# Stores of finished units ahead of two weight loads on SyncE's queue, in a residual matmul with a quantised weight

## The chip, the cores and the metric

The kernel runs on one core of one Trainium2 chip. The metric is the device time of one execution in microseconds (us), lower is better. Times are medians of several runs of the same kernel. The profiled execution is one more run, and its rows come from the hardware profiler.

## The reference, cut to what matters

```
x: (128, 64, 1024) float32, i.e. 8192 rows of 1024; weight: (1024, 1024); lora_A: (64, 1024); lora_B: (1024, 64)
lora_delta = lora_B @ lora_A * 0.5
cb         = codebook / max(|codebook|)                      # 128 entries
scale      = exp(scale_log)                                  # one per row and group of 128 columns
normalized = (weight + lora_delta) / scale
idx        = searchsorted((cb[:-1] + cb[1:]) / 2, normalized)
w          = (cb[idx] - normalized) + normalized
out        = x + x @ (w * scale + lora_delta).T
```

## The kernel before, in words

The weight is worked on in eight tiles (OT = 8) of 128 output rows, and the rows of x in 32 groups (NG) of 256. The identity is added to the weight, so that the product gives x + x @ w.T. Every matmul is done as three passes of rounded parts: high times high, low times high and high times low (`w_hi`, `w_lo`, `x_hi`, `x_lo`).

Until about 174 us two things run beside each other.

The weight stage makes tile after tile. SyncE loads tile t into one of three places of `w_raw` (`load_w`, L269 to L272). TensorE makes the delta of the tile in `p_delta` (`make_delta`, L881) and ScalarE copies it to `delta` (`copy_delta`, L717). VectorE adds it to the tile (`add_delta`, L494) and normalises it (`normalize`, L500); this is done for tile t + 1 in the middle of tile t. Then a chain of steps picks the codebook's value: for each piece k ScalarE makes a mask (`masks`, L745) and VectorE writes a value where the mask is set (`pick`, L535), eight fixed pieces and one or more in a loop (`masks_rest`, L755; `pick_rest`, L546). When all pieces are done, GpSimd finishes the tile (`finish`: L381, L383, L385, L390, L393) and leaves it in `w_eff`. The add at L383 raises the semaphore `q_back`; from then on the tile's place in `w_raw` is free. For the last tile VectorE does the same steps (L575 to L586). TensorE turns the finished tile (`turn_w`, L898, into `p_turn`), ScalarE rounds it to `w_hi` (`hi_of_w`, L721), and VectorE stores the difference in `w_lo` (`lo_of_w`, L524).

The units use the finished columns. A unit is 128 rows of x by 256 output columns: 24 matmuls (L913) that add up in one of three places of `acc`. Four groups of x are kept in SBUF, so that there are 8 row tiles (RT) and 4 blocks of columns (NB), 32 units in all; units 0 to 7 need weight tiles 0 and 1, units 8 to 15 also tiles 2 and 3, and so on. TensorE's order is fixed: `turns_at = {3: 2, 7: 3, 11: 4, 15: 5, 20: 6, 23: 7}` says after which unit which tile (counted from 0) is turned, `deltas_at` the same for the deltas. Unit u may start when unit u - 3 has been copied out of `acc` (`pe.wait_ge(y_ready, u - 2)`), and the first unit of a block when the block's `w_lo` is there.

ScalarE copies unit u from `acc` to one of four places of `y_out` (`put_unit`, L727), at points between its masks that are written out by hand:

```
                act.wait_ge(sums_done, u + 1)
                if u >= 4:
                    act.wait_ge(unit_gone[u % 4], 16 * (u // 4))
                act.copy(y_unit(u), acc_unit(u)).then_inc(y_ready, 1)
```

```
            puts_at = {3: {7: 0, 9: 1}, 4: {2: 2, 4: 3, 6: 4, 7: 5, 9: 6}, 5: {2: 7, 6: 8, 9: 9},
```

The outer number of `puts_at` is the tile, the inner one the piece behind which the unit is copied. From unit 4 on the copy needs the store of unit u - 4 to have landed (`unit_gone`).

SyncE issues all these loads and stores in one order: a load of a tile from t = 3 on waits for `q_back` of tile t - 3, a store (`store_units`, L278 to L282) for `y_ready` of its unit. Whatever is queued behind a waiting instruction stays with it.

After 174 us the rest of the first groups of x is summed up, VectorE combines quarters of the weight (`t_f`), and the remaining 26 groups of x are multiplied with seven instead of eight products of quarters each, in a loop of the same instructions.

Of the kernel before, what the change touches and what calls it, by code (L numbers as in the profile page):

```python
# [34 lines left out]
def cond_residual_kernel(nc, x, codebook, weight, scale_log, lora_a, lora_b, out):  # L35
# [33 lines left out]
    with ExitStack() as ctx:  # L69
# [145 lines left out]
        def y_unit(u):  # L215
            return y_out[:, 0, u % 4 * OB:(u % 4 + 1) * OB]
# [40 lines left out]
        @block.sync  # L257
        def _(sp):
            def load_early(g):
                dst = x_raw[:, 1] if g % 2 else x_even[:]  # L260
                for a in range(Q):
                    sp.dma_start(dst[32 * a:32 * a + 32], xg[g, a]).then_inc(x_in[g % 2], 16)

            def load_x(g, slot):
                for a in range(Q):
                    src = xg[g, a] if isinstance(g, int) else xg[bass.ds(g, 1), a].rearrange("g j b k -> (g j) b k")
                    sp.dma_start(x_raw[32 * a:32 * a + 32, slot], src).then_inc(x_in[slot], 16)

            def load_w(t):  # L269
                if t >= 3:  # L270
                    sp.wait_ge(q_back, t - 2)
                sp.dma_start(w_raw[:, t % 3], wt[t]).then_inc(w_in[t % 3], 16)  # L272

            def next_x(g):
                sp.wait_ge(xt_ready, g - 1)
                load_x(g, g % 2)

            def store_units(first, last):  # L278
                for u in range(first, last):
                    sp.wait_ge(y_ready, u + 1)  # L280
                    t, b = u % RT, u // RT
                    sp.dma_start(og[t][:, b * OB:(b + 1) * OB], y_unit(u)).then_inc(unit_gone[u % 4], 16)  # L282

            sp.dma_start(b_sb, lb).then_inc(b_in, 16)
            sp.dma_start(a_sb[:], lora_a).then_inc(a_in, 16)
            load_w(0)
            load_early(0)
            load_w(1)
            load_early(1)
            load_w(2)  # L290
            sp.wait_ge(xt_ready, 1)
            load_early(2)
            load_w(3)
            sp.wait_ge(xt_ready, 2)
            load_early(3)
            load_w(4)
            load_w(5)
            load_w(6)
            store_units(0, 4)
            load_w(7)  # L300
            store_units(4, 7)
            store_units(7, 16)
            sp.wait_ge(delta_made, OT)
            next_x(RES)
            next_x(RES + 1)
            store_units(16, UNITS - 4)
            next_x(RES + STD)
            store_units(UNITS - 4, UNITS)
            next_x(RES + STD + 1)

            for t in range(2 * STD):
                sp.wait_ge(y_ready, UNITS + t + 1)
                sp.dma_start(og[RT + t], y_out[:, t % 2]).then_inc(y_gone[t % 2], 16)

            def turn(n, last):
                for i in range(2):
                    if not last:
                        sp.wait_ge(turned, n * 4 + 2 * i + 2)
                        load_x(n * 2 + (RES + STD + i + 2), i)
                    for h, wants in ((1, 4), (0, 6)):  # L320
                        row = n * 4 + (2 * (RES + STD + i) + h)
                        dst = og[row] if isinstance(n, int) else og[bass.ds(row, 1)].rearrange("t p o -> (t p) o")
                        if h == 0:
                            sp.wait_ge(c11_copied, n * 2 + (i + 1))
                            sp.nop(nofuse=True)
                        sp.wait_ge(merged, n * 12 + (6 * i + wants))
                        sp.dma_start(dst, y_out[:, h]).then_inc(y_gone[h], 16)

            turns = SG // 2
            with sp.Fori(0, turns - 1) as n:  # L330
                turn(n, False)
            turn(turns - 1, True)
            for i in range(2):
                sp.wait_ge(y_gone[i], 16 * (STD + SG))
# [699 lines left out]
```

## Time and profile before

| what | value |
|---|---|
| time, median of 3 runs | 741.61 us (740.48 to 743.17) |
| the profiled execution | 741.31 us |
| its span | 739.5 us |
| TensorE busy in the span | 674.3 us (91%) |
| VectorE busy | 461.5 us (62%) |
| ScalarE busy | 264.5 us (36%) |
| GpSimd busy | 224.8 us (30%) |
| mean DMA rate | 98 GB/s |

The span is the time from the first to the last instruction of the profiled execution, and all times in rows count from its start. PE is TensorE, DVE is VectorE, ACT is ScalarE, POOL is GpSimd, SP is SyncE; a name with q is the engine's sequencer, which issues DMAs. A row of the order in time has its start, its duration, engine, line and operation, and in brackets how long the engine stood still before it and what ended that. The granted clock (PEclk) is TensorE's, 1.00 for 2.4 GHz and 0.50 for 1.2 GHz. A line such as L727 is a line of the kernel.

### The profile page before, as it was taken

The numbers are of one execution on the slowest core, as the hardware profiler recorded it, in microseconds if no ns is written. First come the engines' busy times: TensorE is split into PE (matmuls) and PEld (weight loads), VectorE is DVE, ScalarE is ACT, GpSimd is POOL, SyncE is SP. The second block draws the span as 40 slices with busy tenths as digits, with TensorE's granted clock in tenths as the row PEclk, the third lists the DMA queues.
The fourth block names the chain that finished last, engine by engine and source line by source line (L and its number), as shares of the span: only waits on it lengthen the run. The fifth ranks groups of instructions, "written<-read, shape, count | busy, mean of one in ns | idle before, by whom it ended". The sixth has DMA issues, their size and how long they took to land.

```text
span 739.5 us, 9624 instructions
## 1 busy us (share of the span) xinstructions
PE 674.3 (91%) x3250; PEld 562.0 (76%) x3250; DVE 461.5 (62%) x497; ACT 264.5 (36%) x336; POOL 224.8 (30%) x165
## 2 busy tenths in 40 slices
PE   3233979898999999999999999999999999999997
PEld 1011968798988888888888888888888888888886
DVE  6999979897962555555555555555555555555542
ACT  2777857863422322222222222222222222222210
POOL 3286755550002222222222222222222222222210
PEclk9999999999999999999999999999999999999999
DMA  9431022170610334444443444434433333333311
GB/s 191 99 79 35 29 58 72 37 161 32 153 56 34 88 113 113 115 113 113 113 113 113 113 113 113 113 113 113 113 113 113 113 105 111 103 113 96 98 57 57
DMA packets 50068, 72.19 MB, mean 98 GB/s; under 512 B 4672, under 2 KB 41664, under 8 KB 50048
## 3 DMA queue, kind: packets, MB, share of 16 engines
q1 hardware_dynamic: 48864, 71.84, 34.8%
q10 hardware_dynamic: 1184, 0.10, 0.2%
q8 instruction: 11, 0.18, 0.1%
q14 instruction: 9, 0.07, 0.0%
HBM read 38.37 MB, written 33.55 MB: 97 GB/s over the span
## 4 chain that ended last, share of the span: by engine, by line
PE 83%; DVE 8%; ACT 3%; issue 2%; DMA 2%; POOL 1%; DVEq 0%; SPq 0%; ACTq 0%
PE acc L913 15%; PE p_delta L953 10%; PE p_delta L952 10%; PE p_delta L954 10%; PE acc L953 6%; PE p_turn L953 6%; PE acc L952 6%; PE p_turn L952 6%; PE acc L954 6%; PE p_turn L954 6%; DVE w_q L535 4%; ACT mask L745 1%; DMA out_dram<-y_out 1%; DVE w_q L546 1%; DMA y_out<-in_condB_codebook_dram 1%
## 5 line engine op out<-in xcount | busy, mean ns | idle before, releaser
L409 POOL TENSOR_TENSOR op_f_s<-op_f_a,op_f_b 128x512 f32<-128x512 f32 x26 | 33.6, 1290 | 407.6 <-DVE op_f_b L634 407.6
L815 ACT CAST op_hi_a<-op_f_a 128x1024 fp32r<-128x1024 f32 x26 | 27.4, 1052 | 273.0 <-DVE op_f_a L634 273.0
L913 PE MATMUL acc<-w_hi,x_hi 128*128 128x256 f32 (+1 forms) x320 | 96.5, 318 | 12.7 <-DVE w_lo L524 9.4
L913 PE MATMUL acc<-w_lo,x_hi 128*128 128x256 f32 (+1 forms) x320 | 94.9, 313 | 0.0
L913 PE MATMUL acc<-w_hi,x_lo 128*128 128x256 f32 (+1 forms) x320 | 94.8, 312 | 0.0
L535 DVE COPY_PREDICATED w_q<-mask,acc 128x1024 f32<-128x1024 uint16 x64 | 84.7, 1324 | 5.3 <-ACT mask L745 2.8
L952 PE MATMUL p_delta<-w_hi,op_hi_a 128*128 128x512 f32 x208 | 80.9, 389 | 0.0
L953 PE MATMUL p_delta<-w_lo,op_hi_a 128*128 128x512 f32 x208 | 80.9, 389 | 0.0
L954 PE MATMUL p_delta<-w_hi,op_lo_a 128*128 128x512 f32 x208 | 80.9, 389 | 0.0
L913 PEld LDWEIGHTS acc<-w_hi,x_hi 128*128 128x128 f32 x320 | 64.0, 200 | 19.9 <-DVE w_lo L524 10.6
L639 DVE TENSOR_TENSOR op_lo_a<-op_f_a,op_hi_a 128x1024 fp32r<-128x1024 f32 x26 | 31.9, 1226 | 65.9 <-POOL op_f_s L415 65.9
L745 ACT ACTIVATE mask<-w_raw,pieces 128x1024 bf16<-128x1024 f32 x64 | 71.2, 1152 | 3.5 <-DVE w_q L535 2.1
L815 ACT CAST op_hi_s<-op_f_s 128x512 fp32r<-128x512 f32 x78 | 48.5, 622 | 52.8 <-POOL op_f_s L409 25.0
L913 PEld LDWEIGHTS acc<-w_lo,x_hi 128*128 128x128 f32 x320 | 64.1, 200 | 2.5
L913 PEld LDWEIGHTS acc<-w_hi,x_lo 128*128 128x128 f32 x320 | 64.0, 200 | 2.5
L643 DVE TENSOR_TENSOR y_out<-y_out,acc 128x512 f32<-128x512 f32 x52 | 35.8, 688 | 44.6 <-PE acc L954 44.6
L643 DVE TENSOR_TENSOR u<-u,p_delta 128x512 f32<-128x512 f32 x26 | 17.9, 688 | 67.2 <-PE p_delta L954 67.2
L639 DVE TENSOR_TENSOR op_lo_s<-op_f_s,op_hi_s 128x512 fp32r<-128x512 f32 x78 | 53.3, 685 | 0.0
L643 DVE TENSOR_TENSOR y_out<-u,p_turn 128x512 f32<-128x512 f32 x52 | 35.6, 684 | 19.5 <-PE p_turn L954 19.5
L881 PE MATMUL p_delta<-a_sb,b_t 64*128 64x512 f32 x32 | 23.0, 856 | 24.9 <-ACT delta L717 22.8
L952 PEld LDWEIGHTS p_delta<-w_hi,op_hi_a 128*128 128x128 f32 x208 | 39.0, 188 | 8.1
L954 PEld LDWEIGHTS p_delta<-w_hi,op_lo_a 128*128 128x128 f32 x208 | 39.0, 188 | 8.1
(129 smaller groups left out, 1513.9 us busy)
## 6 DMA issues: line engine op xcount, KB each, us to landing
x_raw<-in_x_dram SPq DMA_DIRECT2D x120, 256.0 KB, 5.4
out_dram<-y_out SPq DMA_DIRECT2D x56, 512.0 KB, 2.7
w_raw<-in_L_cond_weight_dram SPq DMA_DIRECT2D x8, 512.0 KB, 3.9
out_dram<-y_out SPq DMA_DIRECT2D x32, 128.0 KB, 2.2
x_even<-in_x_dram SPq DMA_DIRECT2D x8, 256.0 KB, 7.0
y_out<-in_L_cond_lora_B_dram SPq DMA_DIRECT2D x1, 256.0 KB, 4.9
a_sb<-in_L_cond_lora_A_dram SPq DMA_DIRECT2D x1, 256.0 KB, 6.4
y_out<-in_condB_codebook_dram ACTq DMA_DIRECT2D x1, 64.0 KB, 5.2
```

The source lines that it names most:

```text
L409: pool.tensor_tensor(s3, a11, s1, ALU.subtract).then_inc(s_made, 1)
L535: dve.copy_predicated(q, mask[:, (t + k - 1) % 4].bitcast(U16), lists[:, NCB + k:NCB + k + 1].broadcast_to([P, I])).then_inc(piece_done, 1)
L546: dve.copy_predicated(q, mask[:, (t + FIXED) % 4].bitcast(U16), value[:, 0:1].broadcast_to([P, I])).then_inc(rest_done, 1)
L639: dve.tensor_tensor(op_lo[k, i][:], op_f[k, i][:], op_hi[k, i][:].bitcast(F32), ALU.subtract).then_inc(op_lo_ready, 1)
L643: dve.tensor_tensor(out, a, b, op).then_inc(merged, 1)
L745: act.activation(mask[:, (t + k - 1) % 4], n, ACT.Relu, bias=pieces[:, 0, k:k + 1]).then_inc(mask_made, 1)
L815: act.copy(op_hi[k, i][:], op_f[k, i][:]).then_inc(op_hi_ready, 1)
L881: ins = pe.matmul(p_delta[:, k:k + H], b_t[:, t * P:(t + 1) * P], a_sb[:, k:k + H], start=True, stop=True)
L913: ins = pe.matmul(dst, xs, ws, start=first, stop=last)
L952: pe.matmul(bank, xh[:, c], hi[:, c], start=opens and c == 0, stop=False, skip_group_check=not opens)
L953: pe.matmul(bank, xh[:, c], lo[:, c], start=False, stop=False, skip_group_check=not opens)
L954: ins = pe.matmul(bank, xl[:, c], hi[:, c], start=False, stop=c == KH - 1, skip_group_check=not opens)
```

## The change

SyncE's order of issue is changed in one place. The stores of units 0 to 3 go ahead of `load_w(6)` and those of units 4 to 7 ahead of `load_w(7)`. `load_w(6)` is the load of the seventh weight tile and waits for the fourth tile's L383 on GpSimd; `load_w(7)` is that of the eighth and waits for the fifth tile's. The loads and stores are otherwise the same, and so are the waits in each. The two calls `store_units(4, 7)` and `store_units(7, 16)` are cut anew at 8, which makes no difference by itself.

```
             load_w(4)
             load_w(5)
+            store_units(0, 4)
             load_w(6)
-            store_units(0, 4)
+            store_units(4, 8)
             load_w(7)
-            store_units(4, 7)
-            store_units(7, 16)
+            store_units(8, 16)
             sp.wait_ge(delta_made, OT)
```

## Rows read from the trace of the kernel before

**Rows 1.** The page: its span, and the issues of one kind of load with size and time to landing.
```profile
span 739.5 us, 9624 instructions
...
w_raw<-in_L_cond_weight_dram SPq DMA_DIRECT2D x8, 512.0 KB, 3.9
```

**Rows 2.** The chain of waits, 89 to 145 us: start, us, engine, tile, line.
```profile
98.59 0.33 SPq L272
...
98.96 4.04 DMA out_dram<-y_out
...
103.60 4.60 PE acc L913 x24
...
109.11 1.02 ACT w_hi L721
...
119.53 0.34 SPq L272
...
124.12 3.14 PE acc L913 x24
...
128.13 2.86 PE acc L913 x24
...
141.74 0.89 PE p_turn L898 x8
```

**Rows 3.** Order in time on ScalarE: copies of units 0, 3, 4, 7 and 8.
```profile
83.83 0.36 ACT L727 COPY y_out<-acc 128x256 f32<-128x256 f32 x1
...
96.03 0.38 ACT L727 COPY y_out<-acc 128x256 f32<-128x256 f32 x1
...
103.08 0.37 ACT L727 COPY y_out<-acc 128x256 f32<-128x256 f32 x1 [4.59 <-DMA out_dram<-y_out]
...
115.35 0.37 ACT L727 COPY y_out<-acc 128x256 f32<-128x256 f32 x1
...
123.69 0.37 ACT L727 COPY y_out<-acc 128x256 f32<-128x256 f32 x1 [3.81 <-DMA out_dram<-y_out]
```

**Rows 4.** Order in time on SyncE's queue: the first four stores.
```profile
98.96 1.96 SPq L282 DMA_DIRECT2D out_dram<-y_out  x4
```

**Rows 5.** Order in time on TensorE: around the gaps at units 7, 8, 11, 16, 24.
```profile
101.10 0.28 PE L913 MATMUL acc<-w_hi,x_lo 128*128 128x256 f32 x1
...
111.43 0.58 PE L913 MATMUL acc<-w_hi,x_hi 128*128 128x256 f32 x1 [2.36 <-DVE w_lo L524]
...
123.43 0.28 PE L913 MATMUL acc<-w_lo,x_hi 128*128 128x256 f32 x1
123.55 0.28 PE L913 MATMUL acc<-w_hi,x_lo 128*128 128x256 f32 x1
...
144.97 0.39 PE L913 MATMUL acc<-w_hi,x_hi 128*128 128x256 f32 x1 [2.36 <-DVE w_lo L524]
...
173.85 0.39 PE L913 MATMUL acc<-w_hi,x_hi 128*128 128x256 f32 x1 [2.36 <-DVE w_lo L524]
```

**Rows 6.** Order in time on VectorE.
```profile
102.47 4.01 DVE L535 COPY_PREDICATED w_q<-mask,acc 128x1024 f32<-128x1024 uint16 x3
110.15 1.23 DVE L524 TENSOR_TENSOR w_lo<-p_turn,w_hi 128x1024 fp32r<-128x1024 f32 x1 [3.67 <-ACT w_hi L721]
...
120.10 1.20 DVE L494 TENSOR_TENSOR w_raw<-w_raw,p_delta 128x1024 f32<-128x1024 f32 x1
...
131.86 2.71 DVE L535 COPY_PREDICATED w_q<-mask,acc 128x1024 f32<-128x1024 uint16 x2 [0.45 <-ACT mask L745]
...
143.69 1.23 DVE L524 TENSOR_TENSOR w_lo<-p_turn,w_hi 128x1024 fp32r<-128x1024 f32 x1 [0.46 <-ACT w_hi L721]
```

**Rows 7.** Order in time on GpSimd: the last step of the fourth tile.
```profile
103.06 0.46 POOL L393 TENSOR_TENSOR w_eff<-w_eff,ident 128x128 f32<-128x128 f32 x1
```

**Rows 8.** Stretches: busy time of each engine, granted clock, DMA share, GB/s.
```profile
103.60:108.10 4.50, 4.50 (x25) 4.50 (x26) 2.81 (x3) 2.22 (x3) 0.00 (x0) 0.62 0.01 2
...
145.00:148.70 3.70, 3.70 (x19) 3.70 (x20) 2.89 (x3) 3.70 (x5) 0.52 (x1) 0.55 0.10 35
...
173.80:230.00 56.20, 56.15 (x338) 50.47 (x339) 43.65 (x23) 20.07 (x22) 5.17 (x4) 1.00 0.28 76
```

## The prediction

> **What bounds the kernel now.** I read the page first. Its span is 739.5 us, beside 741.31 us for the profiled execution, so 1.81 us lie around the span and I leave them alone [rows 1]. TensorE is busy for 91% of the span. Time can be won only where TensorE, or what it waits for, stands still in the weight stage, up to about 174 us. Next the chain of waits from 89 to 145 us, for the order in which things hang together [rows 2]. The reader should see the queue of SyncE in it twice, at 98.59 and at 119.53, each time with the load of a weight tile, which by the code waits for GpSimd's L383, and ahead of something that belongs to another stage: the store of a unit. Then the order in time on each engine, for how long it stands still and when each copy of a unit was really done [rows 3 to 7], and last the granted clock [rows 8].
>
> The first place: SyncE issues the load of the seventh tile at 98.59, when GpSimd has ended L383 for the fourth, and only at 98.96 the store of unit 0, whose copy was done at 83.83 + 0.36 = 84.19 [rows 2, 3]. All four waiting stores go out within 1.96 us [rows 4], so all four copies were there: unit 3's ended at 96.03 + 0.38 = 96.41 [rows 3]. The store takes 4.04 us to land [rows 2]. ScalarE wants unit 0's place in y_out for unit 4, stands still for 4.59 us until 103.08, which means that it came there at 98.49 [rows 3]. TensorE may start unit 7 only when unit 4 is copied (three places of acc), and stands still from 101.22 to 103.60 [rows 2, 5]; the 101.22 is the last matmul's 101.10 and the 0.12 from one matmul to the next. Behind it the chain runs through unit 7, the turn of the fourth tile at 108.20, its rounding on ScalarE (109.11) and the difference on VectorE at 110.15 [rows 2]. VectorE had ended three picks at 102.47 + 4.01 = 106.48 and stood still for 3.67 us [rows 6].
>
> The second place is alike: the load of the eighth tile at 119.53, unit 4's store behind it, and ScalarE's copy of unit 8 held for 3.81 us, from 119.88 to 123.69 [rows 2, 3]. TensorE pays less: unit 10 ended at 123.55 + 0.12 = 123.67 and unit 11 starts at 124.12 [rows 5].
>
> **The change part by part.** No instruction is added or taken away: eight stores change places with two loads on SyncE's queue. The store of 128 KB and the load of 512 KB stay what they are.
>
> (1) Stores 0 to 3 ahead of load 7 (the seventh tile). Each goes out when its copy is done, the first at 84.2 and the last at 96.4. What is queued behind them is load 7, which can go at 98.59. The last of the four copies is done 2.18 us before that, and a store takes 1.96 / 4 = 0.49 us to issue, so load 7 keeps its time, with 1.7 us to spare [rows 2 to 4]. Cost 0. If that cover were gone, the tile is used by VectorE at L494, at 120.10, or 116.43 once VectorE is 3.67 earlier [rows 6]; with 3.9 us to land [rows 1] the load may go out as late as 112.5. So its cost is nothing for the first 13.9 us of lateness.
>
> (2) Unit 0 is gone by about 84.2 + 4.0 = 88.2, ten microseconds before ScalarE comes at 98.49. ScalarE's 4.59 us go. TensorE passes from unit 6 to unit 7 at 101.22 with no gap. A unit of 24 matmuls takes 2.86 us at the full clock, but unit 7 took 4.60 here, at a granted clock of 0.62 as a mean, between the levels 2.4 and 1.2 GHz, after the gap [rows 2, 8]. Without the gap I take 2.86: it ends at 104.1. The fourth tile's w_eff was finished by GpSimd at 103.06 + 0.46 = 103.52 [rows 7], so the turn can start at once, and takes 0.89: 105.0. ScalarE, idle by then, rounds in 1.02: 106.06 [rows 2]. VectorE comes to the difference at 106.48 and finds it ready. So the whole 3.67 us are won, and no more: VectorE's own work is next, with 0.4 us between it and the chain of TensorE.
>
> (3) Unit 8 starts on TensorE when that difference is done: 111.43 - 3.67 = 107.76. Unit 7 leaves a gap on TensorE from 105.0 to 107.76, longer than the 2.36 us that stood ahead of unit 8 before [rows 5], so I let unit 8 keep its low stretch: from 111.43 to 123.67 three units and a product took 12.24 us, and take the same.
>
> (4) Stores 4 to 7 ahead of load 8. Unit 7's copy ended at 115.35 + 0.37 = 115.72 [rows 3]; it moves with ScalarE, whose rounding moved from 109.11 to 105.04, to 111.7. Load 8 went at 119.53 and moves with VectorE's picks, which start GpSimd's work on the tile, to 115.86. So it again finds the four stores issued, 4 us ahead. VectorE needs the tile at L494 only behind its picks at 131.86, or some 127.7 now, and it lands at 119.8 [rows 1, 6]. Cost 0. The 3.81 us of ScalarE are gone, because store 4 was issued at 99 us. TensorE's second gap, 124.12 - 123.67 = 0.45, goes too, and the first matmul of unit 11 pays no restart, about 0.1. Unit 11 starts at 107.76 + 12.24 = 120.0.
>
> (5) From there to the turn of the sixth tile TensorE worked through: 141.74 - 124.12 = 17.62 [rows 2]. It comes at 120.0 + 17.62 - 0.1 = 137.5, 4.2 earlier. VectorE alone would be 3.67 + 0.45 (its wait for a mask at 131.86) + 0.46 (its wait for the rounding at 143.69) = 4.58 earlier [rows 6]. The later of the two sets unit 16, which needs both: TensorE's 4.2. That moves unit 16 from 144.97 to 140.75. The gap before it stays 2.4 us, so I leave its low stretch, too.
>
> (6) Behind unit 16 everything hangs on TensorE and on chains that start from it; nothing there has a time of its own. So 4.2 us go through to the end.
>
> Sum: 741.31 - 4.2 = 737.1 us. The median of the runs before is 741.61 (740.48 to 743.17), 0.3 above the profiled execution; by it one would say 737.4. I keep 737.1.
>
> **The clock, the one term with two bounds.** The trace has four gaps of TensorE of 2.2 to 2.4 us: ahead of units 7, 8, 16 and 24. After the first three the granted clock fell to 1.2 GHz, after the last (at 173.85) it stayed at 2.4 [rows 5, 8]. A fall costs 4.60 - 2.86 = 1.7 us at unit 7, and at unit 16 3.7 us at 0.55, that is up to 3.7 x 0.45 = 1.7. I take 1.6, since a part of that stretch was at the full clock. At unit 8 it matters little: without it VectorE's 4.58 counts, 0.4 more than the sum. At unit 16 it lies on the path: no fall gives 4.58 + 1.6 = 6.2, or 735.1. A fall at unit 24, which this execution did not have, takes 1.6 back: 738.7. I take the execution's own pattern, since most of the gaps stay as long as they were.
>
> The Trainium skill, TensorE: Matmul & The Clock Gate, Part 1: the gate's watch runs free of the kernel's start, so the same kernel can come out with different cold stretches from run to run. By that rule the same gap may be followed by a fall in one run and by none in the next; by the rows alone, the pattern of the profiled execution repeats. Here four like gaps with three falls agree with the rule, and by it the sum would be anything between the two ends that the rows gave.
>
> **The rivals.** (a) Another pattern of the clock, as above, kinder: 735.1. For it: unit 24 shows a gap with no fall. Against it: three in four fell. (b) The same, less kind, a fall at unit 24: 738.7. (c) The gain is had only in part: unit 7 runs at 1.2 GHz even without the gap, or ScalarE meets a new wait ahead of the rounding. The 0.4 us between the chain and VectorE is thin. A slow unit 7 ends at 105.8, the rounding at 107.8, so VectorE wins 2.35 instead of 3.67: with 0.5 behind it 2.9, or 738.4; with the second place not won either, 739.2. (d) The wait was hidden: VectorE's picks set the pace of this stage, and the copies only fill ScalarE. Then 741.3. For it: the rows of VectorE show only 4.58 us of standing still in this stretch that hang on others. Against it: 3.67 of them hang on this very chain [rows 2, 6]. That SyncE's order changes nothing at all belongs here, and the rows speak against it, since the stores went out in a burst behind the load. (e) Slower: SyncE now stands at a copy, with a load behind it. If unit 3's copy were late, load 7 would go out late, and from 112.5 us on VectorE would wait for it. At the pace of the next load, 119.53, it would land at 123.4, 7.0 after 116.43; less the 4.2 won that is 2.8 slower, 744.1. It decides only from 14 us of lateness on, where the row has 2.18 us in hand.
>
> **How the numbers follow.** The forecast of 737.1 (736.2 to 738.0) 0.55; (a) 0.12; (b) 0.13; (c) 0.10; (d) 0.06; (e) 0.04. What a measurement can tell from no change is about 0.3%, or 2.2 us. Faster: the forecast, (a), (b) and (c), 0.90. Same: (d), 0.06. Slower: (e), 0.04. For eight in ten I take in (a) at its 735.1 and (b), and (c) up to its end of 739.2, and leave out (d) and (e): 735.0 to 739.3.
>
> **What would show it.** Step 1: SyncE's stores at 84, 89, 93 and 96 us, load 7 still at 98.6. Step 2: no wait of ScalarE for a store at unit 4; unit 7 at 101.2 with the clock at 1.0; VectorE's difference at 106.5 without standing still. Step 3: unit 8 at 107.8 with a granted clock near 0.5 to 0.65. Step 4: load 8 near 115.9; ScalarE's copy of unit 8 near 116. Step 5: the turn of the sixth tile at 137.5, unit 16 at 140.8. Step 6: unit 24 near 169.6, and an equal distance to the end. I am wrong if load 7 is later than 98.6, if VectorE waits at L494 for a tile, if ScalarE's wait reappears elsewhere ahead of 141 us, or if the second place shortens nothing because TensorE is late there for another reason.

## The result, and the profile after

The changed kernel takes 736.6 us (median of 5 runs, 735.43 to 737.11) against 741.61 us of the kernel before (5 runs, 739.04 to 743.17): a ratio of 0.9933 with a 95% interval of 0.9907 to 0.9959. The forecast was 737.1 us, in 735.0 to 739.3. Timed again beside the experiments, the changed kernel took 736.64 us (7 runs) and the kernel before 740.29 us (23 runs) on the same chip, a ratio of 0.9939 (0.9918 to 0.9961). So the gain of 5.0 us in the first comparison is 3.7 in the larger one; the difference is the kernel before, which spreads over 6 us. Why it spreads is one of the findings below.

The page's first line, for the span:

```profile
span 734.8 us, 9624 instructions
```

It is 4.7 us shorter than before [rows 1]. The order in time on SyncE's queue, start first and duration second:

```profile
84.24 12.59 SPq L282 DMA_DIRECT2D out_dram<-y_out  x4
98.60 0.34 SPq L272 DMA_DIRECT2D w_raw<-in_L_cond_weight_dram  x1
98.98 13.23 SPq L282 DMA_DIRECT2D out_dram<-y_out  x4
115.84 0.34 SPq L272 DMA_DIRECT2D w_raw<-in_L_cond_weight_dram  x1
```

The first four stores no longer go out in 1.96 us behind the load [rows 4] but spread over 12.59 us, as the copies come. Load 7 is where it was, at 98.60, and load 8 is 3.7 earlier. On ScalarE, the copies of units 4, 5, 7 and 8:

```profile
98.44 0.38 ACT L727 COPY y_out<-acc 128x256 f32<-128x256 f32 x1
...
99.74 0.39 ACT L727 COPY y_out<-acc 128x256 f32<-128x256 f32 x1
...
111.48 0.38 ACT L727 COPY y_out<-acc 128x256 f32<-128x256 f32 x1
...
115.90 0.38 ACT L727 COPY y_out<-acc 128x256 f32<-128x256 f32 x1
```

Where the rows of before had 4.59 and 3.81 us in brackets [rows 3], there are no brackets. On VectorE:

```profile
102.51 4.02 DVE L535 COPY_PREDICATED w_q<-mask,acc 128x1024 f32<-128x1024 uint16 x3
106.43 1.21 DVE L524 TENSOR_TENSOR w_lo<-p_turn,w_hi 128x1024 fp32r<-128x1024 f32 x1
...
116.38 1.22 DVE L494 TENSOR_TENSOR w_raw<-w_raw,p_delta 128x1024 f32<-128x1024 f32 x1
...
126.36 4.10 DVE L535 COPY_PREDICATED w_q<-mask,acc 128x1024 f32<-128x1024 uint16 x3 [0.23 <-ACT mask L745]
...
138.96 1.21 DVE L524 TENSOR_TENSOR w_lo<-p_turn,w_hi 128x1024 fp32r<-128x1024 f32 x1
```

The 3.67, 0.45 and 0.46 of [rows 6] are all gone; the 0.23 is the step from one tile's loop to the next. L524 stands at 138.96, 4.73 earlier than its 143.69. On TensorE, the turn of the fourth tile behind unit 7, and units 8, 16 and 24:

```profile
104.16 1.03 PE L898 MATMUL p_turn<-ident,w_eff 128*128 128x128 f32 x8
107.69 0.39 PE L913 MATMUL acc<-w_hi,x_hi 128*128 128x256 f32 x1 [2.49 <-DVE w_lo L524]
...
136.22 1.09 PE L898 MATMUL p_turn<-ident,w_eff 128*128 128x128 f32 x8 [0.17 <-POOL w_eff L393]
140.22 0.39 PE L913 MATMUL acc<-w_hi,x_hi 128*128 128x256 f32 x1 [2.91 <-DVE w_lo L524]
...
169.11 0.39 PE L913 MATMUL acc<-w_hi,x_hi 128*128 128x256 f32 x1 [2.36 <-DVE w_lo L524]
```

The turn, at 108.20 before, stands at 104.16: TensorE has no gap ahead of unit 7 any more, and unit 7 runs at the full clock (the first of the stretches below). Unit 16 is 4.75 earlier and unit 24 4.74 [rows 5]; from unit 24 to the end of the span it is 565.7 us in both (734.8 - 169.11, 739.5 - 173.85). The stretches, with the granted clock as the third figure from the right:

```profile
101.00:104.30 3.30, 3.30 (x30) 3.30 (x29) 3.23 (x4) 0.43 (x1) 2.50 (x2) 1.00 0.36 129
107.70:111.00 3.30, 3.30 (x25) 3.17 (x26) 2.52 (x2) 3.30 (x4) 0.06 (x1) 1.00 0.12 40
140.20:144.00 3.80, 3.78 (x20) 3.78 (x21) 2.99 (x3) 3.80 (x6) 0.55 (x1) 0.60 0.10 35
```

Behind the gap of 2.49 us at unit 8 the clock stayed at 2.4 GHz; behind that at unit 16 it fell to 1.2, as before.

### The profile page after: what moved, and what is told of

The parts are those of the page before. It is cut to its first block, busy times and chain, and to the rows that moved or that the text cites. A ratio compares the mean times of both kernels' runs of the same rounds, so it can differ in the third digit from the quotient of the medians.

```text
span 734.8 us, 9624 instructions
## 1 busy us (share of the span) xinstructions
PE 670.9 (91%) x3250; PEld 558.6 (76%) x3250; DVE 461.3 (63%) x497; ACT 264.7 (36%) x336; POOL 224.9 (31%) x165
## 4 chain that ended last, share of the span: by engine, by line
PE 80%; DVE 10%; ACT 3%; issue 3%; POOL 2%; DMA 1%; DVEq 0%; ACTq 0%; POOLq 0%
PE acc L913 12%; PE p_delta L953 10%; PE p_delta L952 10%; PE p_delta L954 10%; PE p_turn L953 6%; PE acc L953 6%; PE acc L952 6%; PE p_turn L952 6%; PE acc L954 6%; PE p_turn L954 6%; DVE w_q L535 6%; ACT mask L745 2%; DVE w_q L546 1%; DMA s_log<-in_L_cond_scale_log_dram 1%; DVE w_raw L494 1%
## 5 line engine op out<-in xcount | busy, mean ns | idle before, releaser
L913 PE MATMUL acc<-w_hi,x_hi 128*128 128x256 f32 (+1 forms) x320 | 94.7, 312 | 11.2 <-DVE w_lo L524 10.1
L913 PE MATMUL acc<-w_lo,x_hi 128*128 128x256 f32 (+1 forms) x320 | 93.3, 308 | 0.0
L913 PEld LDWEIGHTS acc<-w_hi,x_hi 128*128 128x128 f32 x320 | 62.4, 195 | 18.1 <-DVE w_lo L524 11.2
L913 PEld LDWEIGHTS acc<-w_lo,x_hi 128*128 128x128 f32 x320 | 62.5, 195 | 2.5
L913 PEld LDWEIGHTS acc<-w_hi,x_lo 128*128 128x128 f32 x320 | 62.3, 195 | 2.5
```

The source lines that it names most:

```text
L913: ins = pe.matmul(dst, xs, ws, start=first, stop=last)
```

## The experiments

Every time below is a median beside runs of the kernel before on the same chip (740.3 to 740.4). What changes in them is the order on SyncE's queue, matmuls that fill TensorE's gaps, or both, and in one the engine that issues two loads. A theory or rival with a letter belongs to the expectations, where each is stated with its times; the rivals of the prediction have small letters in brackets.

### One of the two moves alone

```
+            store_units(0, 4)
             load_w(6)
-            store_units(0, 4)
             load_w(7)
-            store_units(4, 7)
-            store_units(7, 16)
+            store_units(4, 16)
```

> Only units 0 to 3 go ahead of load 7; load 8 stays ahead of units 4 to 7. Theory A (the wait of ScalarE for unit 0's store carries the gain, through unit 7, the turn and VectorE's 3.7 us): 3.7 us of the change's 5.0 stay, and since ScalarE waits again at unit 8 (from about 116.0 to 119.9) TensorE's start of unit 11 moves little; 737.4 to 738.0. Rival B (the second place carries it, or both by halves): 739.0 or more.

Measured: 737.95 us (735.83 to 739.82, 12 runs), ratio 0.996 (0.994 to 0.998). From the trace, VectorE and then ScalarE's copy of unit 8:

```profile
103.19 4.02 DVE L534 COPY_PREDICATED w_q<-mask,acc 128x1024 f32<-128x1024 uint16 x3
107.11 1.20 DVE L523 TENSOR_TENSOR w_lo<-p_turn,w_hi 128x1024 fp32r<-128x1024 f32 x1
```

```profile
120.90 0.37 ACT L726 COPY y_out<-acc 128x256 f32<-128x256 f32 x1 [4.18 <-PE acc L912]
```

VectorE's wait ahead of the difference is gone, ScalarE still stands for 4.18 us at unit 8. The bracket names TensorE there, but unit 8's matmuls had ended by 113 us; the chain of waits has the store of unit 4, issued at 116.84 and landing 3.98 us later. This is how a wait for two semaphores reads when the wrong one is named. The first move wins 2.4 us by itself (740.37 to 737.95), inside theory A's 737.4 to 738.0, near its slow end.

```
             load_w(6)
-            store_units(0, 4)
+            store_units(0, 8)
             load_w(7)
-            store_units(4, 7)
-            store_units(7, 16)
+            store_units(8, 16)
```

> Load 7 stays ahead of units 0 to 3; load 8 goes behind units 4 to 7. Theory A: the 3.67 us of VectorE stay lost, ScalarE no longer waits at unit 8, TensorE starts unit 11 up to 0.45 us earlier; 741.0 to 741.6. Rival B: 739.2 or less.

Measured: 740.3 us (738.34 to 742.94, 12 runs), ratio 0.9992 (0.9974 to 1.0011). Theory A's 741.0 to 741.6 missed the level, which it took from the median of 741.61; in the difference it holds, and the second move alone wins nothing that can be told from these times. VectorE stands still there for 3.63 us ahead of its difference. So without fillers the first move carries nearly all that one move alone can carry, and both together win 1.3 us more than the first (737.95 against 736.6).

A comparison inside the profiles is finer, because the start of the execution varies: the load of the sixth tile, ahead of everything that was moved, goes out at 82.78 us in the profile of before and at 83.50 in that of the first move alone. From this load to unit 24 it is 91.07 us before, 87.56 with the first move and 86.81 with both, in three profiles that all have the low clock behind the gaps at units 8 and 16 (for both moves, the second profile of the changed kernel, shown below). By these the first move wins 3.5 us and the second 0.8 beside it.

### Only unit 0's store ahead of load 7

```
+            store_units(0, 1)
             load_w(6)
-            store_units(0, 4)
+            store_units(1, 8)
             load_w(7)
```

(and `store_units(8, 16)` behind it)

> Only unit 0's store goes ahead of load 7; units 1 to 7 between the two loads. Theory A (a wait for one landing): ScalarE is free at unit 4 and waits some 3 us at unit 5 instead, for unit 1's store, until about 103; unit 8 on TensorE and the rounding at 105 come later than that, so the whole gain stays, 736.6. Rival C (what counts is the burst of four stores behind the load, or any wait of ScalarE): 738 to 741.

Measured: 735.79 us (735.49 to 737.44, 9 runs), ratio 0.9945 (0.9925 to 0.9966). ScalarE's row at unit 5:

```profile
103.03 0.37 ACT L727 COPY y_out<-acc 128x256 f32<-128x256 f32 x1 [3.17 <-DMA out_dram<-y_out]
```

It waits for a store for 3.17 us, and this costs nothing that shows: TensorE wants unit 5's place only for unit 8, which waits for VectorE until 107.68. Three of the four stores still go out in a burst behind the load. So in the first place it is neither the burst nor ScalarE's idle time that costs, but the landing of one store, unit 0's, because unit 7 and the turn of the fourth tile hang on it. That the median is 0.8 below the changed kernel's 736.6 is not the order's doing as far as the profile shows: unit 8 starts at 107.68 in it and at 107.69 in the changed kernel's, and it has no low clock behind unit 16's gap, where the five units took 14.66 us against 16.14.

### The loads held by the stores

Load 7 behind more stores, to see from where the new order would cost:

```
-            store_units(0, 4)
+            store_units(0, 8)
             load_w(6)
-            store_units(4, 8)
             load_w(7)
             store_units(8, 16)
```

(against the changed kernel; the second form has 9 for both 8s)

> Load 7 goes behind the stores of units 0 to 7, so that SyncE issues it at about 112.0 instead of 98.6. Theory F (a load held by a store's wait costs nothing for the first 13.9 us, as the prediction's first step says): it lands at about 115.9, ahead of VectorE's L494 at 116.4, so 736.6, no difference to the changed kernel. Rival G (loads on SyncE's queue sit near the path, so that holding them costs at once): each us held costs one, 740 or more.

> Load 7 goes behind the stores of units 0 to 8, so that SyncE issues it at about 116.3 and it lands at about 120.2. Theory F: VectorE now stands still at L494 from 116.4 to 120.2, 3.8 us, and the time is 736.6 + 3.8 = 740.4; the wait of the rival for a slower end, seen from where it sets in. Rival H (other slack behind L494 takes it up): under 738.5.

Measured: 736.57 us (735.63 to 738.09, 6 runs) for 8, ratio 0.9941 (0.9919 to 0.9962); 740.54 us (738.73 to 744.0, 12 runs) for 9, ratio 1.0002 (0.9984 to 1.0019). SyncE's queue of the first, where x2 is both loads, then SyncE's two loads and VectorE's L494 (L493 here) of the second:

```profile
84.07 27.96 SPq L282 DMA_DIRECT2D out_dram<-y_out  x8
112.07 3.87 SPq L272 DMA_DIRECT2D w_raw<-in_L_cond_weight_dram  x2
```

```profile
116.93 0.92 SPq L272 DMA_DIRECT2D w_raw<-in_L_cond_weight_dram  x2
```

```profile
120.56 1.22 DVE L493 TENSOR_TENSOR w_raw<-w_raw,p_delta 128x1024 f32<-128x1024 f32 x1 [3.77 <-DMA w_raw<-in_L_cond_weight_dram]
```

Load 7 issued 13.5 us late costs nothing. At 116.93 it costs VectorE 3.77 us and the kernel 4.0, the whole gain. The slack of 13.9 us that the prediction worked out from the rows lies between the two; 18.3 us of lateness less the 3.77 of waiting is 14.6. It is a little more than 13.9 because this load landed in 3.61 us and not in 3.9. So the place where the rival for a slower end begins is right, too.

### The loads taken off SyncE's queue

```
                 pool.wait_ge(q_back, t + 1)
+                if t in (3, 4):
+                    pool.dma_start(w_raw[:, t % 3], wt[t + 3]).then_inc(w_late[t - 3], 16)
                 pool.tensor_tensor(wg, wg, sc, ALU.mult).then_inc(q_scaled, 1)
```

SyncE issues `store_units(0, 16)` without them, and VectorE waits for `w_late` for these two tiles.

> The order of the stores as on the queue of before, but loads 7 and 8 are issued by GpSimd itself behind its L383, so that no load stands between SyncE's stores. Theory A (what counts is that no store waits behind a load for GpSimd; where the load stands is indifferent): ScalarE waits for no store, VectorE's 3.7 us go, 736.6 to 737.2 with GpSimd's issue of a load or two on its own chain. Rival J (the gain is in the order of the transfers on the queue): 739 or more.

Measured: 736.91 us (736.58 to 737.82, 6 runs), ratio 0.9947 (0.9927 to 0.9967). GpSimd's issue and VectorE's difference:

```profile
99.14 0.77 POOL L383 DMA_DIRECT2D w_raw<-in_L_cond_weight_dram  x1 [0.31 <-POOL w_q L380]
```

```profile
107.10 1.23 DVE L526 TENSOR_TENSOR w_lo<-p_turn,w_hi 128x1024 fp32r<-128x1024 f32 x1 [0.30 <-ACT w_hi L723]
```

The same gain by another way: with no load between SyncE's stores, wherever the load stands, the wait is gone. Together with the late load that cost nothing, this leaves the waiting load in front of the stores as the cause, and not the order of the transfers. Here the turn of the fourth tile is late by 0.37 us for GpSimd, and VectorE stands for 0.30: the 0.4 us that the prediction called thin are used up by about 1 us on GpSimd.

### The clock: fillers in TensorE's gaps

Fillers are matmuls of the size of a unit's, issued by `keep_busy`, into a place of PSUM (the memory that holds `acc` and `p_turn`) that is written anew afterwards. The result does not change.

```
+                if b in fills_at:
+                    pe.wait_ge(y_ready, b * RT - 2)
+                    keep_busy(acc_unit(b * RT), fills_at[b])
                 pe.wait_ge(wlo_ready, 2 * b + 2)
...
+                    if u == 7:
+                        pe.wait_ge(wlo_ready, 3)
+                        keep_busy(p_turn[:, 0:2].rearrange("p c n -> p (c n)"), 17)
                     if u >= 3:
                         pe.wait_ge(y_ready, u - 2)
```

First the kernel before with the filler ahead of unit 7 alone (the second part):

> The order of before, with 17 more matmuls of 256 columns on TensorE in its gap ahead of unit 7 (into p_turn, overwritten later; the result is not touched). Theory D (of VectorE's 3.7 us, 1.7 are the low clock of unit 7): unit 7 takes 2.9 instead of 4.6, VectorE stands still for about 2.0 instead of 3.7, 739.9. Rival E (the wait alone carries it, or the filler delays unit 7 as much): 741.3 or more.

Measured: 740.64 us (737.87 to 743.13, 12 runs), ratio 0.9995 (0.9973 to 1.0017). Theory D's mechanism shows, its time does not. The chain of waits, then VectorE's difference and ScalarE's copy of unit 8:

```profile
103.63 3.12 PE acc L913 x24
106.75 0.89 PE p_turn L898 x8
...
118.13 0.34 SPq L272
...
118.52 5.01 DMA out_dram<-y_out
...
124.03 4.47 PE acc L913 x24
128.50 1.05 PE p_turn L898 x8
```

```profile
108.71 1.23 DVE L524 TENSOR_TENSOR w_lo<-p_turn,w_hi 128x1024 fp32r<-128x1024 f32 x1 [1.96 <-ACT w_hi L721]
```

```profile
123.60 0.37 ACT L727 COPY y_out<-acc 128x256 f32<-128x256 f32 x1 [5.17 <-DMA out_dram<-y_out]
```

Unit 7 takes 3.12 instead of 4.60 and VectorE stands for 1.96 instead of 3.67. But at the second place unit 4's store stands behind load 8. The load goes out 1.4 us earlier (118.13 for 119.53), and the store then takes 5.01 us to land where it took 3.71; why, no run shows. So ScalarE's copy of unit 8 comes at 123.60, no more than 0.09 earlier. ScalarE waits 5.17 us there instead of 3.81, TensorE's gap ahead of unit 11 grows from 0.29 to 3.04, and unit 11 falls into the low clock (4.47 instead of 3.14). In this profile the gain is given back at the second place, by the slower landing and the clock; the median says only that nothing was won. A second place on the same path can take back what was won at the first, and this is a reason why the second move, worth nothing that can be told alone, is worth something beside the first.

Then the changed kernel with fillers ahead of units 8, 16 and 24:

> The changed kernel with 18, 20 and 16 more matmuls of 256 columns on TensorE in its gaps ahead of units 8, 16 and 24 (into the places of acc that these units overwrite; the result is not touched). Theory D (the low clock behind the gap at unit 16 lies on the path, 1.5 us, and which gaps it follows varies from run to run): the clock stays at 1.0 from 75 us on, about 735.1, with less spread than the changed kernel. Rival I (the fall is hidden behind VectorE, or the filler delays the units as much): 736.6 or more.

Measured: 735.06 us (734.89 to 735.32, 6 runs), ratio 0.9921 (0.9902 to 0.9941), the best of the study. The two stretches that correspond to those above:

```profile
107.50:111.00 3.50, 3.47 (x25) 3.23 (x26) 2.69 (x3) 3.50 (x4) 0.22 (x1) 1.00 0.11 37
140.00:144.00 4.00, 3.90 (x32) 3.90 (x33) 3.19 (x4) 4.00 (x6) 0.65 (x1) 1.00 0.10 33
```

The clock is at 2.4 GHz in both, and the six runs lie within 0.43 us. Last, a row of four with a steady clock: the kernel before and each move alone, with fillers in their gaps (units 7 and 11 too where a copy waits), beside the changed kernel unaltered:

> The kernel before with filler matmuls on TensorE in every gap of the weight stage from unit 7 on (ahead of units 7, 8, 11, 16, 24; the result is not touched), so that the clock stays at 2.4 GHz. Theory D (the clock's falls make the spread of the kernel before, and beside the two waits for stores one of about 1.5 us at unit 16 is on the path): 739.6, all runs within 1 us. Rival K (the spread comes from elsewhere): the runs spread over 4 us or more as before.

> Stores 0 to 3 ahead of load 7 alone, with fillers ahead of units 8, 11, 16, 24. Theory L (with a steady clock the two places are each worth something, and do not add up): unit 11 still waits for unit 8's copy until 121, so 3.1 us of the 4.5 are won: 736.5. Rival B (the halves add up): what first and second win sums to the whole.

> Stores 4 to 7 ahead of load 8 alone, with fillers ahead of units 7, 8, 16, 24. Theory L: VectorE stands still for 2.0 us ahead of 109, but no copy waits at unit 8: 737.2, that is 2.4 won against the kernel before at a steady clock. Rival M (the second place is worth nothing, as the runs without fillers say): 739.6.

> The changed kernel unaltered, beside the three above on the same chip: 736.6; at the steady clock it had 735.1. Theory D: another profile of it may show the clock fall at other gaps, with the time within 735.4 to 737.5. Rival K: the falls stand where they stood.

| clock steadied by fillers | us | range, runs |
|---|---|---|
| order of before | 738.89 | 738.62 to 739.31, 12 |
| first move alone | 737.3 | 735.82 to 737.63, 9 |
| second move alone | 737.49 | 736.96 to 737.75, 9 |
| both (the run above) | 735.06 | 734.89 to 735.32, 6 |
| both, no fillers | 736.64 | 736.18 to 738.57, 7 |
| order of before, no fillers | 740.29 | 738.37 to 744.62, 23 |

With a steady clock the change wins 738.89 - 735.06 = 3.8 us, the first move 1.6 and the second 1.4. Up to 0.7 of each is the fillers' own. In the order of before 22 of them stand ahead of unit 11, and they outlast the wait that they fill; TensorE's fillers and ScalarE's copy of unit 8:

```profile
120.62 2.80 PE L927 MATMUL p_turn<-w_hi,x_hi 128*128 128x256 f32 x22
```

```profile
122.30 0.37 ACT L727 COPY y_out<-acc 128x256 f32<-128x256 f32 x1 [4.05 <-DMA out_dram<-y_out]
```

The copy is done at 122.67, and unit 11 starts at 123.43, when the fillers end. So the two waits are worth 3.1 to 3.8 us. One more measure lies between the two: four of the 23 runs of before without fillers had a mean granted clock of 1.000 and took 738.37 to 738.79, about 3.6 above 735.06.

Each move is worth something alone, 0.7 to 1.6 us. Whether the two add up to the whole stays open: by the medians they give 3.0 of 3.8, but from the sixth tile's load to unit 24 the four profiles have 88.56, 86.31, 86.99 and 84.88 us in the order of the table, and by these 2.3 and 1.6 of 3.7. Theory L had them worth 3.1 and 2.4 of 4.5; it was right that both are worth something, and wrong in the sizes. The kernel with the order of before is 0.7 us faster than expected, since unit 4's store landed early enough for the copy at 122.30, and it would be faster still with fewer fillers. With the first move alone ScalarE still waits 4.44 us at unit 8, so that unit 11 starts at 121.28, as without fillers.

Rival M falls, and rival K for the spread: the order of before spreads over 0.7 us with the fillers and over 6.3 without. The runs without fillers say the same by their clocks: beside the four at 1.000, three of the 23 had 0.990 and took 744.37 to 744.62.

The profile of the changed kernel in the last run shows another pattern of the clock than its first one. Its stretches behind the gaps at units 8, 16 and 24, and its rows of TensorE at 16 and 24:

```profile
107.70:111.00 3.30, 3.23 (x16) 3.23 (x17) 2.57 (x3) 3.30 (x5) 0.02 (x1) 0.55 0.12 40
140.80:144.80 4.00, 3.95 (x23) 3.96 (x24) 3.19 (x3) 4.00 (x6) 0.73 (x1) 0.67 0.10 33
169.00:175.00 6.00, 5.29 (x32) 5.29 (x33) 5.90 (x4) 0.37 (x1) 0.00 (x0) 0.72 0.01 3
```

```profile
140.85 0.39 PE L913 MATMUL acc<-w_hi,x_hi 128*128 128x256 f32 x1 [2.36 <-DVE w_lo L524]
...
169.71 0.58 PE L913 MATMUL acc<-w_hi,x_hi 128*128 128x256 f32 x1 [2.36 <-DVE w_lo L524]
```

Here the clock fell at all three, and this execution took 738.57 us.

## Why the prediction was right, and where a step missed

**Step 1**, the four stores ahead of load 7 at no cost: right. Load 7 went at 98.60 (98.59 before), and the slack behind it was at least 13.5 us and about 14.6 by the two late loads.

**Step 2**, ScalarE's 4.59 us gone and with it VectorE's 3.67: right. The difference started at 106.43 (106.48 forecast). The gap of TensorE at unit 7 and the low clock behind it went together. The 1.7 us that the prediction read from the rows for the low clock at unit 7 (4.60 - 2.86) is what the filler ahead of unit 7 took from VectorE's wait (3.67 to 1.96).

**Step 3**, unit 8 keeps its low stretch: missed in the profile of the result, where the clock stayed at 2.4 GHz behind 2.49 us of standing still. It held in the second profile of the same kernel, at 0.55. What the miss would mean the prediction had said: VectorE's 4.58 counts then instead of TensorE's 4.2.

**Step 4**, the second place: right in its times, too low in its price. Load 8 at 115.84 (115.86 forecast), the copy of unit 8 at 115.90 (near 116). The prediction priced the second place at 0.5 us. Beside the first move it is worth 0.8 by the profiles of like clock and 1.3 in the times; with a steady clock it is 1.4 by the profiles and 2.2 in the times (737.3 to 735.06).

**Step 5**, TensorE decides unit 16 at 140.75, VectorE alone would give 4.58: since step 3 missed, TensorE came 5.5 us early (136.22 for 141.74; it even waited 0.17 for GpSimd), and VectorE decided, so that unit 16 started at 140.22. This is where the 4.2 of the sum became 4.75: 3.72 at the difference, the 0.45 and the 0.46, and 0.1 beside. In the second profile, with step 3 as forecast, unit 16 started at 140.85, and from the sixth tile's load to unit 24 it is 91.07 - 86.81 = 4.3 us less than before: the 4.2 of the sum.

**Step 6**, all of it goes through to the end: right, to 0.05 us in the distance from unit 24 to the end.

**The size.** Against the profiled execution the sum said 4.2 less, and the span became 4.7 less. By medians the first comparison gave 5.0 and the larger one 3.7. The waits alone are 3.1 to 3.8. The rest depends on where the clock falls in an execution, which moves the kernel before over 6 us and the changed one over about 3. That 737.1 lies only 0.5 from the measured 736.6 is in part luck: the sum started from one execution of before, 1.0 us slower than the larger median of 740.3, and its gain of 4.2 is 0.5 larger than that comparison's 3.7.

**The rivals.** (b) happens: the 738.7 that it gave for a fall at unit 24 is what the second profile of the changed kernel shows, 738.57. (a), no fall at unit 16, is in neither profile of it. With unit 0's store alone moved up the profile has no fall there and took 735.62; since it keeps the one at unit 8, the prediction's terms give 741.31 - 4.2 - 1.6 = 735.5. With no fall at all, in the run with fillers, it is 735.06, for the 735.1 of (a), which takes the 4.58 and so needs none at unit 8 either. The Trainium skill, TensorE: Matmul & The Clock Gate, Part 1, with its rule that the same kernel can have different cold stretches from run to run, is borne out by the two profiles of the changed kernel. (c) did not come, though its thin 0.4 us showed when GpSimd was given the loads. (d), a hidden wait, falls with the order in time on VectorE. (e) begins with a load issued somewhere between 112.1 and 116.9 us.

## What to carry to other kernels

Look on a queue for an instruction that waits for one chain and stands ahead of one that another chain is waiting for; the chain of waits shows it as a load followed at once by a store. Before exchanging them, take two numbers from the rows: how long the one that moves up has been ready, and how late the one that moves back is first missed. Where two such places lie on one path, removing the first alone can let the work arrive early at the second and wait there, so move both, and judge neither by itself.

## What the runs showed of the hardware that was not expected

In two executions of the changed kernel the same gap of TensorE was followed by the full clock in one and by the low clock in the other: 2.49 us at unit 8 (1.00 and 0.55) and 2.36 us at unit 24 (1.00 and 0.72). This was most of the kernel's spread: 6.3 us without fillers and 0.7 with them in the order of before, 2.4 against 0.43 in the changed one. A fall costs about 1.5 us where TensorE leads: the five units from unit 16 on took 16.15 us with it in the kernel before and 14.66 in the run with fillers. The filler matmuls, which compute nothing that is used, won 1.4 us (740.29 to 738.89) and 1.6 us (736.64 to 735.06).
